# A macaron block on one core: the first routing's loads, empty rows, statistics and the copy of x put in another order

**Profiler page.** One profiled execution on the slowest core, in us unless ns is written; L12 is line 12 of the kernel. 1 busy time (PEld: TensorE's weight loads), 2 busy tenths in 40 slices (PEclk: granted clock), 3 DMA queues, 4 the chain that ended last, 5 costly groups with the idle time before them and its releaser, 6 DMA issues.

```text
span 593.2 us, 11158 instructions
## 1 busy us (share of the span) xinstructions
PE 476.7 (80%) x3080; PEld 315.4 (53%) x3083; DVE 346.3 (58%) x1826; ACT 315.2 (53%) x624; POOL 222.0 (37%) x265
## 2 busy tenths in 40 slices
PE   2555389999555789889899999989998954999991
PEld 2444157777323446556565555656565532777770
DVE  2675214343229786878979799788966442234330
ACT  3444134444325467686776867777786530544440
POOL 1577403454734240230605316152122332045555
PEclk9999989999968689999999999999999965999997
DMA  7811434554425100000000000000000012455530
GB/s 240 254 46 48 172 119 145 176 167 145 130 77 194 61 2 2 19 1 2 19 6 23 16 6 28 11 24 11 28 11 28 22 33 61 129 154 173 155 122 34
DMA packets 44841, 45.92 MB, mean 77 GB/s; under 512 B 4936, under 2 KB 34017, under 8 KB 44761
## 3 DMA queue, kind: packets, MB, share of 16 engines
q1 hardware_dynamic: 40184, 37.13, 20.5%
q0 software_dynamic: 4608, 8.22, 4.0%
HBM read 29.61 MB, written 19.17 MB: 82 GB/s over the span
## 4 chain that ended last, share of the span: by engine, by line
PE 46%; DVE 28%; issue 8%; DMA 7%; ACT 5%; POOL 3%; SPq 1%; POOLq 0%; ACTq 0%; DVEq 0%
PE b L612 12%; DVE junk L1192 11%; PE sc L602 11%; PE b L771 3%; PE sc L710 2%; DMA slots<-pay,slot_i 2%; DMA rows<-slots 2%; PE b L682 2%; POOL slots L1341 2%; PE b L591 2%; PE b L626 2%; ACT qT L1007 2%; ACT xn L869 1%; PE b L551 1%; PE b L779 1%
## 5 line engine op out<-in xcount | busy, mean ns | idle before, releaser
L1192 DVE CUSTOM_DVE_ANT_0 junk<-sc,cht 128x256 bf16<-128x256 f32 (+1 forms) x256 | 82.2, 387 | 8.8 <-PE sc L710 7.3
L1341 POOL DMA_INDIRECT slots<-pay,slot_i x64 | 63.8, 996 | 39.1 <-issue 21.1
L913 ACT ACTIVATE hT<-sc 128x320 f32<-128x320 f32 x128 | 56.0, 438 | 39.9 <-PE sc L602 29.1
L612 PE MATMUL b<-hT,w2s 128*128 128x320 f32 x256 | 75.2, 439 | 0.0
L602 PE MATMUL sc<-enT,w1s 128*128 128x320 f32 x256 | 74.4, 435 | 0.5 <-DVE enT L1155 0.4
L1387 POOL COPY vaug<-vall 128x64 f32<-128x64 f32 x32 | 8.4, 266 | 175.7 <-PE b L779 112.2
L771 PE MATMUL b<-probs,vaug 128*32 128x256 f32 x448 | 61.3, 388 | 0.0
L1362 POOL DMA_INDIRECT x<-yrow,ytok x40 | 38.9, 974 | 58.4 <-DVE yrow L1165 48.6
L1147 DVE TENSOR_SCALAR en<-rows 128x128 f32<-128x128 f32 (+1 forms) x80 | 22.5, 367 | 64.4 <-DMA rows<-slots 64.3
L1362 POOL DMA_INDIRECT out<-yrow,ytok x40 | 39.0, 974 | 54.3 <-DVE yrow L1165 44.6
L977 ACT ACTIVATE probs<-sc 128x1024 f32<-128x1024 f32 x48 | 49.1, 1023 | 18.4 <-PE sc L739 18.4
(11 more groups left out here) (142 smaller groups left out, 947.9 us busy)
## 6 DMA issues: line engine op xcount, KB each, us to landing
w1s<-in_L_ffn_w SPq DMA_DIRECT2D x32, 256.0 KB, 3.0
w2s<-in_L_ffn_w SPq DMA_DIRECT2D x32, 256.0 KB, 2.8
slots<-fresh SPq DMA_DIRECT2D x16, 330.0 KB, 4.6
rows<-slots SPq DMA_DIRECT2D x16, 330.0 KB, 3.4
xall<-in_L_attn_x SPq DMA_DIRECT2D x8, 256.0 KB, 4.4
xall<-x SPq DMA_DIRECT2D x8, 256.0 KB, 2.8
out<-xall SPq DMA_DIRECT2D x8, 256.0 KB, 2.3
slots<-pay,slot_i POOLq DMA_INDIRECT x64, 2.3
```

What stands on the lines that cost most here:

```text
L612: last = mm(yps[a], w2s[a][:, f, :], hT[a][:, f, :], start=(f == 0), stop=(f == FC - 1))
L913: nc.scalar.activation(hT[a][:, f, :], hid[f], ACT.Gelu_apprx_tanh).then_inc(e_gelu, 1)
L1192: ins = v.tensor_tensor_reduce(junk[:, H // 2 * h + i, lo:], sc[h][:, i // G, 2 * P * (i % G) + lo:2 * P * (i % G + 1)], tab16["window"][: ...
L1341: gp.indirect_dma_start(out=slots_d[phase], out_offset=bass.IndirectOffsetOnAxis(ap=slot_i[s][:, t:t + 1], axis=0), in_=pay[s][:, t, :], i ...
```

**Old kernel.**

| | us |
|---|---|
| median of 3 runs | 594.5 (591.72 to 596.08) |
| the profiled execution | 595.05 |
| its span, first to last instruction | 593.2 |
| PE busy | 476.7 (80%) |
| DVE, ACT busy | 346.3, 315.2 |
| GpSimd busy | 222.0 (37%) |

**Computes.**

```python
x = x + 0.5 * ffn(layernorm(x))      # the first routing and its experts
x = x + attn(layernorm(x))
x = x + 0.5 * ffn(layernorm(x))      # the second routing and its experts

def ffn(x):                          # 16 experts, capacity 320 rows each
    logits = tokens @ gate_w.T
    top1 = argmax(logits)
    rank = position of the token among those of its expert
    keep = rank < capacity
    weight = softmax(logits)[top1]
    out = weight * (gelu(row @ w1[top1]) @ w2[top1])   # 128 -> 512 -> 128, kept tokens only
```

**Patch.** SP's order becomes x0, the three tables, x1, x2, the eight fills, x3 to x7, the experts' and attention's weights, and then the copy of x to x1. The constant `fresh` is no longer loaded: GpSimd writes the tile with two memsets at the start, and a third makes the exponent `nhalf`, which leaves the table. Mean, variance and rstd have a buffer for each of the 8 batches. DVE does means(0) before it waits for the tables; then shift(0), means(1), means(2), shift(1) ahead of the first routing, shift(2) between route and place of batch 0, later shifts right behind the places of two batches before, and means(3) after batch 0, means(4) and (5) after batch 1, means(6) and (7) after batch 3. GpSimd does the powers of batches 0 to 2 ahead of the scatters, the power of 3 after batch 0, and those of 4 and 5 and of 6 and 7 in one instruction each (128x8) after batches 1 and 3. All four engines' loops over the batches are written out. The second routing uses `mv[0]`, `veps[0]`, `rstd[0]` and `nhalf` as operands. The diff, without the declarations:

```diff
@@ -200,9 +197,10 @@
-        mv = [sb(f"mv{i}", [P, TB, 2]) for i in range(2)]
-        veps = sb("veps", [P, TB])
-        rstd = [sb(f"rstd{i}", [P, TB]) for i in range(2)]
+        mv_b = sb("mv", [P, B, TB, 2])
+        veps_b = sb("veps", [P, B, TB])
+        rstd_b = sb("rstd", [P, B, TB])
+        mv, veps, rstd = ([a[:, b] for b in range(B)] for a in (mv_b, veps_b, rstd_b))
@@ -442,21 +439,22 @@
 
         @block.sync
         def _(sp):
-            sp.dma_start(xall[:, 0:TB, :], x_b[0]).then_inc(x_in[0], 16)
+            def load(b):
+                wait(sp, x_in[b % 2], 16 * (b // 2))
+                sp.dma_start(xall[:, TB * b:TB * (b + 1), :], x_b[b]).then_inc(x_in[b % 2], 16)
+            load(0)
             sp.dma_start(cft[:, :], cf_d).then_inc(tables_in, 16)
             sp.dma_start(gw[:, :], gate_w).then_inc(tables_in, 16)
             sp.dma_start(cht[:, :], ch_d).then_inc(tables_in, 16)
-            sp.dma_start(fresh[:], fresh_d).then_inc(fresh_in, 16)
-            sp.dma_start(xall[:, TB:2 * TB, :], x_b[1]).then_inc(x_in[1], 16)
-            for b in range(2, B):
-                if b == 4:
-                    sp.wait_ge(fresh_in, 16)
-                    for a in range(PAIRS):
-                        sp.dma_start(slots_p[0][a], fresh[:]).then_inc(fresh_out[0], 16)
-                sp.wait_ge(x_in[b % 2], 16 * (b // 2))
-                sp.dma_start(xall[:, TB * b:TB * (b + 1), :], x_b[b]).then_inc(x_in[b % 2], 16)
+            load(1)
+            load(2)
+            sp.wait_ge(fresh_made, 2)
+            for a in range(PAIRS):
+                sp.dma_start(slots_p[0][a], fresh[:]).then_inc(fresh_out[0], 16)
+            for b in range(3, B):
+                load(b)
             for i in range(2):
                 sp.dma_start(w1s[i][:, :], w1[i]).then_inc(w1_in[i], 16)
                 sp.dma_start(w2s[i][:], w2_e[i]).then_inc(w2_in[i], 16)
@@ -468,6 +466,7 @@
                          head_dirs.rearrange("h c -> (h c)").unsqueeze(0).to_broadcast([P, H * 3])).then_inc(weights_in, 16)
             sp.dma_start(hs4[:, :], head_scales.unsqueeze(0).to_broadcast([P, H])).then_inc(weights_in, 16)
             sp.dma_start(kT[KR:KR + MR].rearrange("r k t p -> r k (t p)"), ones_d).then_inc(weights_in, 16)
+            sp.dma_start(x1_d, x_rows).then_inc(x_copied, 16)
 
             def experts(phase):
                 g0 = PAIRS * phase
@@ -477,9 +476,6 @@
 
                 sp.wait_ge(fresh_out[phase], 16 * PAIRS)
                 sp.dma_start(rows[:, 0], slots_p[phase][0]).then_inc(rows_in, 16)
-                if phase == 0:
-                    sp.dma_start(x1_d, x_rows).then_inc(x_copied, 16)
 
                 def step(p):
                     g = p + g0
@@ -884,19 +881,20 @@
                 act.wait_ge(r_diff, g + 1)
                 nc.scalar.activation(lexp[:].rearrange("p t e -> p (t e)"), ldiff[:].rearrange("p t e -> p (t e)"), ACT.Exp).then_inc(r_exp, 1)
 
-            def route_step(k, j, u):
+            def route_step(k):
                 if has(k + 1, B):
                     r_norm_wait(k + 1)
-                    normalise((k + 1) * TB, xn, rstd[(u + 1) % 2], nbias, r_xn)
+                    normalise((k + 1) * TB, xn, rstd[k + 1], nbias, r_xn)
                     r_copy(k + 1)
                 if has(k, B):
                     r_exps(k)
-                    wait_apart(act, x_in[u], j * 16 + 16)
-                    wait_apart(act, scattered[u], j * (16 * TB))
-                    nc.scalar.copy(pay[u][:, :, 0:D], tiles(k * TB, TB)).then_inc(r_payx, 1)
-            sweep2(act, route_step, -1, R_LO, R_HI, B)
+                    act.wait_ge(x_in[k % 2], 16 * (k // 2 + 1))
+                    wait(act, scattered[k % 2], 16 * TB * (k // 2))
+                    nc.scalar.copy(pay[k % 2][:, :, 0:D], tiles(k * TB, TB)).then_inc(r_payx, 1)
+            for k in range(-1, B):
+                route_step(k)
 
             def experts(phase):
                 g0 = PAIRS * phase
@@ -1120,19 +1114,30 @@
                 link(v.scalar_tensor_tensor(slot[:, :], slot[:, :], NOWHERE, valid[:, :], ALU.subtract, ALU.mult))
                 v.tensor_scalar(slot_i[s][:, :], slot[:, :], NOWHERE, None, ALU.add).then_inc(r_slots, 1)
 
-            def route_step(k, j, u):
-                if has(k + 1, B):
-                    r_shift_of(k + 1, (u + 1) % 2)
-                if has(k, B):
-                    r_route(k, u, j * (16 * TB), b5)
-                if has(k + 2, B):
-                    dve.wait_ge(x_in[u], j * 16 + 32)
-                    means((k + 2) * TB, stats, mv[u], veps, r_var)
-                if has(k, B):
-                    r_place(k, u)
+            def r_means(k):
+                dve.wait_ge(x_in[k % 2], 16 * (k // 2 + 1))
+                means(k * TB, stats, mv[k], veps[k], r_var)
+            r_means(0)
+            dve.wait_ge(tables_in, 48)
             fresh_ranks()
-            sweep2(dve, route_step, -2, R_LO, R_HI, B, [(chain, 2 * ROUTE_LINKS)])
+            r_shift_of(0, 0)
+            r_means(1)
+            r_means(2)
+            r_shift_of(1, 1)
+            for k in range(B):
+                r_route(k, k % 2, k, 16 * TB * (k // 2), b5)
+                if k == 0:
+                    r_shift_of(2, 2)
+                r_place(k, k % 2)
+                if 0 < k and has(k + 2, B):
+                    r_shift_of(k + 2, k + 2)
+                if k == 0:
+                    r_means(3)
+                if k in (1, 3):
+                    r_means(k + 3)
+                    r_means(k + 4)
 
             def experts(phase):
                 g0 = PAIRS * phase
@@ -1327,12 +1332,18 @@
                 pool.wait_ge(pool_chain, chain.up())
 
 
+            gp.memset(fresh[:, :, 0:TOKEN], 0.0).then_inc(fresh_made, 1)
+            gp.memset(fresh[:, :, TOKEN], NOWHERE).then_inc(fresh_made, 1)
+            link(gp.memset(nhalf[:], -0.5))
             gp.memset(vaug[:, :, :, HD:2 * HD], 1.0)
-            pool.wait_ge(tables_in, 48)
 
             def rstds(g, ve, r, var, done):
                 pool.wait_ge(var, g + 1)
-                gp.tensor_tensor(r[:, :], ve[:, :], tab["nhalf"], ALU.pow).then_inc(done, 1)
+                gp.tensor_tensor(r[:, :], ve[:, :], nhalf[:, 0], ALU.pow).then_inc(done, 1)
+            def rstds_of_two(g):
+                pool.wait_ge(r_var, g + 2)
+                gp.tensor_tensor(rstd_b[:, g:g + 2], veps_b[:, g:g + 2], nhalf[:], ALU.pow).then_inc(r_rstd, 2)
 
             def scatter(g, s, phase, which=range(TB)):
                 wait_apart(pool, r_slots, g + 1)
@@ -1341,16 +1352,15 @@
                     gp.indirect_dma_start(out=slots_d[phase], out_offset=bass.IndirectOffsetOnAxis(ap=slot_i[s][:, t:t + 1], axis=0),
                                           in_=pay[s][:, t, :], in_offset=None, bounds_check=E * CAP - 1, oob_is_err=False).then_inc(scattered[s], 16)
 
-            def route_step(k, j, u):
-                if has(k + 2, B):
-                    rstds(k + 2, veps, rstd[u], r_var, r_rstd)
-                if has(k, B):
-                    if isinstance(k, int) and k == 0:
-                        pool.wait_ge(fresh_out[0], 16 * PAIRS)
-                    scatter(k, u, 0)
-            sweep2(pool, route_step, -2, R_LO, R_HI, B)
+            for k in range(3):
+                rstds(k, veps[k], rstd[k], r_var, r_rstd)
+            pool.wait_ge(fresh_out[0], 16 * PAIRS)
+            for k in range(B):
+                scatter(k, k % 2, 0)
+                if k == 0:
+                    rstds(3, veps[3], rstd[3], r_var, r_rstd)
+                if k in (1, 3):
+                    rstds_of_two(k + 3)
 
             def experts(phase):
                 g0 = PAIRS * phase
```

More of the change, by code:

```diff
@@ L72, in constants @@
     add("token", np.arange(TB)[None, :] * P + p[:, None])
-    add("nhalf", np.full((P, TB), -0.5))
     row = np.arange(P)[:, None]
@@ L102, in constants @@
         rows[r, r // 3] = 1.0
-    fresh = np.zeros((P, PC, ROW), np.float32)
-    fresh[:, :, TOKEN] = NOWHERE
     bf16 = mybir.dt.np(BF16)
     return (np.concatenate(list(tabs.values()), 1), at, np.concatenate(list(tabs16.values()), 1).astype(bf16), ath,
-            rows.astype(bf16), fresh)
+            rows.astype(bf16))
 class Count:
@@ L154, in macaron @@
 def macaron(nc, x, Wq, Wk, Wv, Wo, head_scales, head_dirs, gate_w, w1, w2, out):
-    cf, at, ch, ath, kr_ones, fresh_rows = constants()
+    cf, at, ch, ath, kr_ones = constants()
     cf_d = nc.inline_tensor(cf, "tables")
@@ L158, in macaron @@
     ones_d = nc.inline_tensor(kr_ones, "max_rows")
-    fresh_d = nc.inline_tensor(fresh_rows, "fresh_rows")
-    cf_d, ch_d, ones_d, fresh_d = (a.ap() if hasattr(a, "ap") and callable(a.ap) else a for a in (cf_d, ch_d, ones_d, fresh_d))
+    cf_d, ch_d, ones_d = (a.ap() if hasattr(a, "ap") and callable(a.ap) else a for a in (cf_d, ch_d, ones_d))
     slots_d = [nc.dram_tensor(f"slots{i}", (E * CAP, ROW), F32, kind="Internal").ap() for i in range(2)]
@@ L188, in macaron @@
```

(14 more changed lines are left out.)

8 lines of the change are left out of this document (2 added, 6 removed).

**After the run.** Change in run time: -0.92%.

| | before | after |
|---|---|---|
| median, us | 593.6 (591.56 to 596.55, 10 runs) | 588.66 (586.85 to 591.26, 10 runs) |
| ratio of the runs taken side by side | | 0.9908, 95% interval 0.9886 to 0.9931 |
| profiled execution, time / span, us | 595.05 / 593.2 | 588.75 / 586.8 |
| first scatter of the run | 20.55 | 16.43 |
| last scatter of the run | 66.51 | 65.25 |

The change is faster by 0.9%, 4.9 us between the medians where 8.9 was forecast. The lower four rows of the table cut the span into stages, and the differences between them say where the time went.

What follows compares the result with a forecast made beforehand. TensorE carries the whole span; the first 69 us are the fills' landing, the scatter run and a landing. Scatters 6.0, copy −0.5, second read 1.7, clock 1.7: 8.9 off 595.05 gives 586.2 us; forecast 584 to 588.5, range 582.5 to 591.0.

Steps and rivals of the forecast that it cites:

- Fills and first scatter: Kernel start: fills issued earlier and statistics started earlier bring the first scatter from 20.55 to 15.6, a gain of 5.0 us.
- the upper bound of 16.5: Kernel start: latest time GpSimd takes up the fills, if the queue ahead of them adds a further us.
- x3 held: Load of x3, now behind the fills: must land by 17.4 for means(3), expected 16 to 17.5; each us beyond is lost.
- The walk through the scatter run: GpSimd's 32 scatters, from 15.6 to 60.5: slots ready ahead of every batch by 0.2 to 2.7 us; last landing 62.8.
- The double power: GpSimd's 128x8 power within the scatter run: taken as 1.9 us, between 1.05 and 2.1; all powers 4.85 instead of 5.3.
- rival E: Scatter run: DVE, not GpSimd, sets the pace; last landing 64.2, 1.4 later; 589.3 us with the clock unhelped; chance 0.06.
- The copy: Copy of x to x1 beside scatters 2 and 3: issued at 26.5, lasting 10.2 us, charged 0.5 us, bounds 0 and 4.4.
- rival A: Scatter run: the copy holds the scatters, costing up to 4.4 us instead of 0.5, to 590.1 us; chance 0.13.
- The upper bound of 4.4: Copy's highest price in us: no scatter lands until the copy is over at 36.7, so place(3) comes at 38.4 instead of 34.
- Second read and clock: First experts: read takes 3.4 us, closing TensorE's gap before the second pair (1.7 us); the clock fall behind it goes (1.7 us).
- Rival B: Experts' start: after standing still some 9 us TensorE runs six us at half speed, costing 3 us, to 589; chance 0.10.
- Rival D: Scatter run: copy lasts longer; each us past 32 delays GpSimd by one; from 41.2 no gain, from 47 over 1% slower; chance 0.05.

Runs made afterwards that it cites:

- copy back: The changed kernel with the copy of x to x1 again behind the first read of rows, its old place: 587.77 us, ratio to before 0.9878.
- the copy by batch: The changed kernel with x1 written from x on chip, one batch at a time between scatters: 585.97 us (0.9859), taken again 588.27 us (0.9891).
- gap kernels: The copy by batch plus a further 2 MB copy behind the first read of rows, or that and 512 KB more: 586.12 and 592.58 us.
- the second execution: The changed kernel, unaltered, measured and profiled once more: 587.93 us, ratio to before 0.9896.

**Why the prediction was right in direction, and short in size.**

The medians lie 4.9 us apart where 8.9 was forecast. 588.66 is inside the range of 582.5 to 591.0, just above the 584 to 588.5 that had the chance of 0.56, and the ratio of 0.9908 is just within the 1% that the prediction counts as no change.

**Fills and first scatter: 5.0 forecast, 4.1 measured.** The eight fills were issued from 3.83 (forecast 4.2), landed at 15.46 (14.4) and were taken up at 16.43 (15.4). The term of 10.2 us for eight fills, with tables and two loads ahead of them, measured 11.6. That lies at the upper bound of 16.5, and over the executions of this order the first scatter went at 15.9 to 17.1, in four of ten past the bound. The slots of batch 0 were ready at 14.67 (15.4), so the fills alone set the start. x3 held: its statistics began at 16.08.

**The walk through the scatter run held, without the copy.** It gave 44.9 us; the five executions without the 2 MB copy beside the scatters (copy back, and the copy by batch with its gap kernels) took 44.83 to 45.09. The double power, taken as 1.9 between 1.05 and 2.1, took 1.73 and 1.68. The margin over DVE was thinner than walked: two pauses of 0.8 for `slot_i` (one in the shortest run), behind the double powers, where 0.2 to 2.7 us to spare had been forecast. Less the issue's 0.30 in each, rival E was right in kind for 1.0 of its 1.4 us; the powers gave back 0.4 (4.5 in all, where 4.85 was taken).

**The copy: 0.5 forecast, 3.8 measured** (4.55 less the 0.79 that is there without it), and 2.2 in the second execution. This is the term that failed, and rival A, at a chance of 0.13, is what came in. The step at fault took the landing of 5.11 as what a scatter suffers under the heaviest load. But the loads in flight then were not one long DRAM-to-DRAM copy, and the row that bears on it was at hand: the DMA view of the old copy's stretch, 69 to 80 us of before.
```profile
DMA packets 464, 3.01 MB, mean 273 GB/s; under 512 B 62, under 2 KB 62, under 8 KB 432
```
There too 464 less 432 are 32 packets of over 8 KB. The step at fault priced the share of the engines alone, and neither the shape of the transfer nor that the scatter run, once it is earlier, has less slack against the copy's end. Beside 512-byte packets the copy's part of the pause was 0.7, near the 0.5. The upper bound of 4.4 (nothing lands before the copy is over) was what happened: the scatter landed at 36.3, 0.2 after the copy. The copy was issued at 24.73 (26.5) and took 11.4 (10.2).

**Second read and clock: 1.7 and 1.7, confirmed.** The gap is gone, the read took 3.0, and the clock stayed at full level from 71.45 on; the gap kernels show that both belong together. The experts won 4.16: 1.68 of gap, 1.7 of clock, 0.65 in the five matmuls of that turn (0.71 instead of 1.36), a term that I had not counted, and 0.1 unexplained.

**Rival B came in its mechanism, without its price, and in both kernels.** TensorE paused for 10.66 us before the experts in the change too (the row at 67.66) and went on at 1.2 GHz, as shown at the result. In before it was the same:
```profile
69.29 3.19 PE L540 MATMUL sc<-cht 128*128 128x512 bf16 x7 [10.52 <-DMA slots<-pay,slot_i]
```
These follow each other every 0.427 us, and the first record of the clock stands at 72.50. In all 13 profiled executions the pause was 10.1 to 11.0 us, the matmuls of `warm` behind it began at some 0.43 us each, and the up-projection that follows ran at its full pace, 0.27 us from one matmul to the next (0.53 where the clock is at 0.51). So the slow stretch fell on the matmuls that compute nothing and on some of the first transposes; it is not in the difference between the kernels. The prediction read the earlier trace rows as a pause that left the clock at 1.00. That reading was wrong: both of the pauses it names ended at 1.2 GHz. That `warm` is what keeps B's price away follows from these rows alone; no run leaves it out.

**Rival D** did not come as a loss: the copy ended at 36.1, under its 41.2. But its rule, a us of delay for each us that the copy ends after 32, gives 4.1 there, close to the 3.8: A and D told the same wait.

In sum: 1.26 (of 6.0 less 0.5) by the end of the scatters, 4.16 (of 3.4) in the experts. What is missing at the first, 4.25, is 0.83 at the first scatter, 3.26 in the copy (3.76 less the 0.5) and 0.16 in the rest of the run. The attention with the second routing, whose work is the same, adds a 1.0 that is no gain of the change; that part of the time is luck. It took 355.2 to 359.6 us over the 13 profiled executions of this study, and it goes with the clock: TensorE was granted 1.2 GHz for 46.5 us of it in the shortest and for 59.2 in the longest, 55.4 in before and 49.5 in the change, and over the 13 each us more at that level goes with 0.30 us more of time (correlation 0.96). What makes the clock fall for longer in one execution than in another is not shown. By the medians the gain is 4.9, by the stages ahead of the attention 5.4.

**Is there a better version?** The copy by batch has the end of the first experts at 154.9 and 155.4, the change at 158.5 and 157.2: some 2 to 3.5 us ahead in the stage that it touches. In the time it is 0.9859 and 0.9891 of before, the change 0.9908 and 0.9896; the intervals overlap, and the attention's spread is as large as the difference. The copy in 512-byte rows, a change of one line, ends the first experts at 155.05 and has 0.9859, in one execution and one set of runs. So the copy by batch beats the kernel before, and is ahead of the change in its stage, but not in a time that these runs can tell apart.

**Open:** whether the 4.3 us of late landing and 0.7 of pause that are left with 512-byte packets come from the bytes or from the number of packets; how much of the pause the length of the packets alone makes, with one execution of each shorter size; why the copy in its old place let the second read through in 6.87 us in one version.

**What to carry to other kernels.**

Before a transfer is moved beside others, ask when it will end, and read in the DMA view how long its packets are: here a contiguous 2 MB copy in DRAM went as 32 packets of 64 KB, and beside it a small scatter landed in 6.3 to 9.7 us instead of 2.3, each time just behind the copy; beside the same bytes in shorter packets it landed in 6.6 to 7.1, ahead of the copy's end, and with the bytes written in pieces between the scatters no pause was added. A moved transfer is priced by who waits for its new neighbours, as a scatter's landing was waited for by a buffer, the buffer by DVE and DVE by GpSimd. The same copy made the scatter run 1.1 us longer in the old order and 2.2 and 3.8 in the new one, which was further ahead when the copy ended. And a small gap of TensorE can cost twice: 1.68 us of standing still, and as much again at the lower clock behind it. Before a clock of 1.00 in a table is trusted, compare the pace of two equal matmuls.

**What the runs showed of the hardware that I had not expected.**

- The same 2 MB from DRAM to DRAM beside the scatters took 11.4 and 9.7 us in 64 KB packets and 9.9 in 512-byte rows, so short packets cost this copy nothing here.
- A power of 128x8 on GpSimd took 1.73 and 1.68 us, one of 128x4 1.01 to 1.07: by these two sizes 0.3 to 0.5 of it, an estimate, does not grow with the elements.
- After gaps of 1.68, 2.20 and 3.44 us in the experts TensorE went on at 1.2 GHz; after the one of 0.73 it stayed at 2.4 GHz. Behind the pause of 10.66 us ahead of the experts it began at 1.2 GHz too (0.427 us for a matmul that takes 0.216 later), on matmuls that compute nothing.
